# Decay tables of a linear-attention kernel: computed in its prologue, or brought in ready from memory

## The chip, the cores and the metric

One Trainium2 chip. The program runs on all 8 cores, each with its own inputs and its own copy of the work; nothing is exchanged between cores. The metric is the device time of the slowest core in microseconds (us); lower is better. In the profile the engines are PE (matmul; PEld is its weight load), DVE (the vector engine), ACT (the scalar engine), POOL (GpSimd) and SP (the engine that only issues transfers). L followed by a number is a line of the kernel before.

## The reference

Four sequences of 4096 tokens with 2048 features go through one layer. Its attention is linear attention with a decay per head (16 heads of 128 features), computed in chunks of 128 tokens, beside a gated feed-forward part with integer weights.

```python
slopes = [start ** (i + 1) for i in range(16)]      # start = 2 ** -0.5
lam = exp(-slopes); pos = arange(128)
decay_q = lam[:, None] ** (pos + 1.0)
decay_k = lam[:, None] ** (127.0 - pos)
diff = pos[:, None] - pos[None, :]
dmask = where(diff >= 0, lam ** maximum(diff, 0.0), 0.0)
lam_c = lam ** 128
# for each chunk:
inter = (q * decay_q) @ S
intra = ((q @ k.T) * dmask) @ v
S = lam_c * S + (k * decay_k).T @ v
# layer:
xn = layernorm(x)
out = x + attn(xn) @ w_out.T + b_out + ffn(xn)
# ffn: silu(xn @ Wg.T) * (xn @ Wu.T) @ Wd.T, with W = (Wq - 128) * scale
```

The tables decay_q, decay_k, dmask and lam_c depend on no input; they are constants of the layer.

## The kernel before

Each core takes one half (2048 tokens) of one of the four sequences. Core c works on sequence c // 2; the state S that enters the second half is found by running keys and values of the first half too, so every core does the same work, and a column of ones or zeros (`mcol`) drops that state on the cores of the first halves.

The order of the work is written out by hand. A small class, `Planner`, collects every operation in program order with the buffers that it reads and writes, and `finalize` turns the dependencies into semaphore waits. Each engine runs its own list in order. There are three transfer queues: `syncq` (issued by SP), `gq` (issued by POOL) and `scq` (issued by ACT). A wait that the Planner finds stands ahead of the instruction, so what is behind it on the same engine waits too. All that the prologue touches is tracked as one buffer, `C`: any prologue instruction that reads or writes `C` waits for the last writer of `C` on every other engine, whichever tile that was.

The stages are these.

- P0, the prologue (L345 to L442): small inputs are loaded, and tables are built. `dkh` is decay_k as a column per head, `dqf` is decay_q spread over all 128 partitions, `dmaskT` is the transposed decay mask of all heads, `lamcr` is lam_c spread over the partitions, and `dscr` is the feed-forward scale spread over the partitions. A row of 2048 numbers is spread over the partitions by four matmuls of 512 columns with a column of ones, `onesf`, and each is evicted from the same PSUM tile before the next may start.
- P1a (L444 to L511): layer norm of the first half. Sixteen tiles of 128 tokens are loaded into `xtile` and `ap8` in turn (L453), and summed on DVE (L456) and ACT (L462). Then come the square root (L483), a second load of each tile (L493), the normalization (L498), transposes on PE (L505) and copies into `big8`. Between the tiles an item of P3b is done: 128 rows of the down weights `dT` are loaded on the POOL queue, rescaled on DVE (L622, L625) and stored (L628).
- P1b: keys and values of the first half (L554) from slabs of `wqkvT`.
- P2, P1c, P3: layer norm of the second half, the state of the first half, and queries, keys and values of the second.
- P4: the attention chunks and the output projection. It uses the tables.
- P5 and P6: the feed-forward part.

In the prologue of before, SP issues nine loads (L346 to L362). Two of them, `diffcT` and `causT` (64 KB each), go into corners of `xtile` and `ap8`, the two tiles that the layer norm loads into next. POOL issues the load of `identb` (L364) only when all nine have landed, since they all write `C`. DVE's first instruction (L366) waits for `identb` in turn. Then come L366 to L369 (four memsets), L370 to L378 (square root of the squared slopes, exponentials for `dkh` and `l16`), L381 to L389 (slopes spread over partitions, into `t1`), L392 to L400 (times the position difference, exponential, times the causal mask, into `dmaskT`), L405 to L415 (the row for `dqf`: product, exponential, spread), L418 to L426 (`lamcr`) and L429 to L435 (`dscr`). After that POOL loads the biases and issues the first load of `dT`.

```python
P.op("dve", lambda: nc.vector.memset(onesf[:], 1.0), reads=[C], writes=[C])
P.dma("gq", lambda: nc.gpsimd.dma_start(out=identb[:], in_=identf), writes=[C])
```

## Time and profile before

| what | us |
|---|---|
| median of the two timed runs | 7263.82 |
| the two timed runs | 6863.43 and 7664.22 |
| the profiled execution, its own time | 6841.51 |
| its span, from the first to the last instruction of the slowest core (core 4) | 6839.9 |
| spans of all eight cores in it | 6796.5 to 6839.9 |

The profile page and the views are of core 4 of the profiled execution. Its own time is 1.6 us more than its span. It stands 22 us below the lower of the two timed runs and 422 us below their median; the two timed runs of the same program lie 801 us apart.

### The profile page before, as it was taken

To read this page: it belongs to the slowest core of one execution; us is meant where nothing else is said; L and a number is where in the kernel's file an instruction comes from. 1 tells how busy PE (TensorE), PEld (TensorE's weight loads), DVE (VectorE), ACT (ScalarE), POOL (GpSimd) and SP (SyncE) were. 2 spreads that over 40 slices of the span, in tenths; PEclk is the share of its full clock that TensorE was granted. 3 is DMA by queue.
4 is the path that set the end of the run, shared out by engine and by line. 5 is a ranking of instruction groups with operands and counts; after the bars stand their busy time and mean duration, and the time that the engine had idled before them with its cause. 6 is when DMAs were issued, how large, how long until landed. Compare 5 with 4: busy or idle time off the path is not lost.

```text
span 6839.9 us, 55375 instructions; the slowest of 8 cores (6796.5 to 6839.9 us)
## 1 busy us (share of the span) xinstructions
PE 4827.5 (71%) x21154; PEld 1987.7 (29%) x21154; DVE 1052.9 (15%) x983; ACT 684.8 (10%) x1019; POOL 355.1 (5%) x497
## 2 busy tenths in 40 slices
PE   1168880158888806776888888888888777777777
PEld 0123330123333303333333333333333322222222
DVE  3410004450000023342000000000000000000001
ACT  2001112001111100010111111111111100000000
POOL 0000000000000000000000000000000010000000
PEclk9999995569999957777999999999999988888888
DMA  3542235732222352113344444433344388788887
GB/s 115 157 92 63 63 66 183 200 92 66 65 67 63 80 119 72 67 71 90 45 46 47 46 47 46 46 45 46 42 47 46 69 252 257 251 254 256 255 259 245
DMA packets 577492, 758.86 MB, mean 111 GB/s; under 512 B 285893, under 2 KB 466390, under 8 KB 560598
## 3 DMA queue, kind: packets, MB, share of 16 engines
q0 software_dynamic: 354288, 293.68, 26.0%
q1 hardware_dynamic: 128600, 310.62, 14.0%
q10 hardware_dynamic: 94352, 151.03, 6.0%
q8 instruction: 179, 2.93, 0.2%
q14 instruction: 73, 0.60, 0.0%
HBM read 755.29 MB, written 150.99 MB: 132 GB/s over the span
## 4 chain that ended last, share of the span: by engine, by line
issue 38%; PEld 22%; DMA 16%; PEldq 12%; DVE 8%; SPq 2%; ACT 1%; another core or an unknown queue 0%; DVEq 0%; ACTq 0%; POOL 0%; POOLq 0%
PEldq L175 11%; PEld PA L554 6%; PEld PA L837 5%; DMA attnsb<-dT 5%; PEld PB L845 4%; DMA wstream<-wqkvT 2%; DMA wd_s<-attnsb 2%; DVE attnsb L625 2%; DVE wstream L824 1%; SPq L926 1%; DMA kc<-wd_s 1%; PEldq L171 1%; PEld PD L913 1%; PEld PC L913 1%; PEld PC L785 1%
## 5 line engine op out<-in xcount | busy, mean ns | idle before, releaser
L554 PE MATMUL PA<-wstream,big 128*128 128x512 bf16 x5120 | 1222.4, 392 | 275.6 <-DMA wstream<-wqkvT 201.4
L837 PE MATMUL PA<-big,wstream 128*128 128x512 bf16 x4096 | 992.8, 398 | 287.5 <-DVE wstream L824 237.1
L845 PE MATMUL PB<-big,wstream 128*128 128x512 bf16 x4096 | 925.0, 379 | 66.6 <-issue 66.5
L554 PEld LDWEIGHTS PA<-wstream,big 128*128 128x128 bf16 x5120 | 487.3, 100 | 945.5 <-issue 452.9
L837 PEld LDWEIGHTS PA<-big,wstream 128*128 128x128 bf16 x4096 | 398.7, 101 | 881.4 <-issue 497.6
L845 PEld LDWEIGHTS PB<-big,wstream 128*128 128x128 bf16 x4096 | 382.2, 97 | 609.4 <-issue 185.5
L864 DVE TENSOR_TENSOR stg<-sg,uu 128x512 bf16<-128x512 bf16 x256 | 109.0, 426 | 2031.6 <-ACT uu L859 2031.6
L564 ACT CAST stg<-PA 128x512 bf16<-128x512 f32 x320 | 186.6, 585 | 1962.5 <-PEq L175 1391.4
L622 DVE TENSOR_SCALAR attnsb<-attnsb 128x2048 bf16<-128x2048 bf16 x64 | 44.4, 694 | 1740.5 <-DMA attnsb<-dT 1740.5
L785 PE MATMUL PC<-big,attnsb 128*128 128x512 bf16 x1024 | 256.5, 408 | 55.2 <-DMA big<-woutT 26.7
L854 ACT ACTIVATE sg<-PA,gssb 128x512 bf16<-128x512 f32 x256 | 175.9, 687 | 1061.8 <-PEq L175 1017.6
L505 PE MATMUL PT<-identb,qch 128*128 128x128 bf16 x256 | 32.7, 308 | 330.2 <-DVE qch L498 328.9
L859 ACT ACTIVATE uu<-PB,ussb 128x512 bf16<-128x512 f32 x256 | 175.9, 687 | 814.5 <-PEq L175 814.5
L913 PE MATMUL PA<-vc,big 128*128 128x512 bf16 x256 | 79.2, 391 | 158.0 <-DMA big<-hsi_s 125.7
L938 DVE COPY t<-PA 128x1024 f32<-128x1024 f32 x8 | 9.8, 1224 | 1112.5 <-PEq L175 1112.5
L812 POOL DMA_DIRECT2D wstream<-gT x64 | 73.0, 1141 | 1887.5 <-PEq L175 1855.4
L785 PEld LDWEIGHTS PC<-big,attnsb 128*128 128x128 bf16 x1024 | 100.9, 103 | 195.5 <-issue 104.3
L505 PE MATMUL PT<-identb,kpc 128*128 128x128 bf16 x256 | 32.7, 309 | 170.2 <-DVE kpc L498 168.9
L625 DVE TENSOR_TENSOR attnsb<-attnsb,dscr 128x2048 bf16<-128x2048 bf16 x64 | 146.7, 2292 | 6.8 <-DVE attnsb L622 0.2
L913 PE MATMUL PA<-kc,big 128*128 128x512 bf16 x256 | 78.8, 390 | 90.8 <-DMA kc<-wd_s 62.7
L559 PE MATMUL PA<-rowpool,onesb 1*128 1x512 bf16 x320 | 124.5, 389 | 1.6
L715 PE MATMUL PT<-identb,qch 128*128 128x128 bf16 x128 | 13.4, 268 | 157.5 <-DVE kfm L708 155.7
(144 smaller groups left out, 3224.1 us busy)
## 6 DMA issues: line engine op xcount, KB each, us to landing
vc<-wd_s POOLq DMA_DIRECT2D x128, 512.0 KB, 5.1
kpc<-wd_s POOLq DMA_DIRECT2D x128, 512.0 KB, 5.0
kc<-wd_s SPq DMA_DIRECT2D x128, 512.0 KB, 5.0
kfm<-wd_s SPq DMA_DIRECT2D x128, 512.0 KB, 5.0
wstream<-wqkvT POOLq DMA_DIRECT2D x40, 1024.0 KB, 12.5
attnsb<-dT POOLq DMA_DIRECT2D x64, 512.0 KB, 6.9
wd_s<-attnsb ACTq DMA_DIRECT2D x64, 512.0 KB, 2.7
xtile<-xm SPq DMA_DIRECT2D x32, 1024.0 KB, 7.4
```

The source lines that it names most:

```text
L175: eng.drain(fusable=False).then_inc(inc_sem, inc)
L554: nc.tensor.matmul(pav, big8v[:, hch, tc * 128:(tc + 1) * 128], wsv[:, hch, :], start=(hch == 0), stop=False),
L559: P.op("pe", lambda fcol=fcol, pav=pav: nc.tensor.matmul(pav, onesb[:, 0:128], bqkv_bf[:, fcol * FC:(fcol + 1) * FC], start=False, stop=True),
L564: P.op("act", lambda tci=tci, pav=pav: nc.scalar.copy(stg[:, tci * FC:(tci + 1) * FC], pav), reads=[pab], writes=[hb])
L625: P.op("dve", lambda: nc.vector.tensor_tensor(attnsb[:, 0:D], attnsb[:, 0:D], dscr[:, 0:D], ALU.mult), reads=[C, B["attnsb"]], writes=[B[" ...
L785: nc.tensor.matmul(PCt[:, fsub * FC:(fsub + 1) * FC], attnsb[:, dch * 128:(dch + 1) * 128], wov[:, dch, fo:fo + FC], start=(dch == 0), sto ...
L837: nc.tensor.matmul(pav, wstream[:, goff + hch * 128: goff + (hch + 1) * 128], big8v[:, hch, tb * FC:(tb + 1) * FC], start=(hch == 0), stop ...
L845: nc.tensor.matmul(pbv, wstream[:, uoff + hch * 128: uoff + (hch + 1) * 128], big8v[:, hch, tb * FC:(tb + 1) * FC], start=(hch == 0), stop ...
L854: nc.scalar.activation(sg[:, tpar * FC:(tpar + 1) * FC], pav, AF.Silu, scale=gssb[:, ib:ib + 1]),
L859: nc.scalar.activation(uu[:, tpar * FC:(tpar + 1) * FC], pbv, AF.Copy, scale=ussb[:, ib:ib + 1]),
L864: P.op("dve", lambda tb=tb, tpar=tpar: nc.vector.tensor_tensor(stg[:, tb * FC:(tb + 1) * FC], sg[:, tpar * FC:(tpar + 1) * FC], uu[:, tpar ...
L913: po=po, wdst=wdst, slab=slab: nc.tensor.matmul(pst[:, po:po + FC], slab[:, ib, tcs * 128:(tcs + 1) * 128], wdst[:, fq * FC:(fq + 1) * FC] ...
```

## The change

The four tables are no longer computed by the kernel. They come in as four inputs, `dkh_in` (128x16), `dqf_in` (1x2048), `dmaskT_in` (128x2048, float32, 1 MB) and `lamc_in` (1x16), in place of five (`slope_sq`, `posp1t`, `poskr`, `diffcT`, `causT`). The numbers are bit patterns written into the source. `dkh` and `l16` are loaded into their own tiles; `dqf_in` goes into the row `rowB`, which is then spread as before; `dmaskT_in` goes into `t1`, and one DVE instruction copies it to bfloat16. The square root, the exponentials, the spreading of the slopes and the three products are gone. The spreading of `dqf`, `lamcr` and `dscr` is as it was. Nothing after the prologue is changed.

```diff
-    slope_sq = inp("slope_sq", [1, H])
-    posp1t = inp("posp1t", [1, H * CH])
-    poskr = inp("poskr", [1, 128])
-    diffcT = inp("diffcT", [128, 128])
-    causT = inp("causT", [128, 128])
+    dkh_in = inp("dkh_in", [128, H])
+    dqf_in = inp("dqf_in", [1, H * CH])
+    dmaskT_in = inp("dmaskT_in", [128, H * CH])
+    lamc_in = inp("lamc_in", [1, H])
...
-        P.dma("syncq", lambda: nc.sync.dma_start(out=slp[:], in_=slope_sq),
+        P.dma("syncq", lambda: nc.sync.dma_start(out=dkh[:], in_=dkh_in),
               writes=[C])
         P.dma("syncq", lambda: nc.sync.dma_start(out=dscr[0:1, :], in_=dsc),
               writes=[C])
-        P.dma("syncq", lambda: nc.sync.dma_start(out=xtile[0:128, 0:128],
-                                                 in_=diffcT),
-              writes=[C, B["xt0"]])
-        P.dma("syncq", lambda: nc.sync.dma_start(out=ap8[0:128, 0:128],
-                                                 in_=causT),
-              writes=[C, *AP8])
-        P.dma("syncq", lambda: nc.sync.dma_start(out=rowA[:, 0:128], in_=poskr),
+        P.dma("syncq", lambda: nc.sync.dma_start(out=t1[:], in_=dmaskT_in),
+              writes=[C, B["t1"]])
+        P.dma("syncq", lambda: nc.sync.dma_start(out=rowB[:, 0:D], in_=dqf_in),
               writes=[C])
-        P.dma("syncq", lambda: nc.sync.dma_start(out=rowB[:, 0:D], in_=posp1t),
+        P.dma("syncq", lambda: nc.sync.dma_start(out=l16[:], in_=lamc_in),
               writes=[C])
...
-        P.op("act", lambda: nc.scalar.activation(slp[:], slp[:], AF.Sqrt),
-             reads=[C], writes=[C])
...
-        P.op("act", lambda: nc.scalar.activation(rowB[:, 0:D], rowB[:, 0:D],
-                                                 AF.Exp, scale=-1.0),
-             reads=[C], writes=[C])
+        P.op("dve", lambda: nc.vector.tensor_copy(dmaskT[:], t1[:]),
+             reads=[C, B["t1"]], writes=[C])
```

The second "..." of the diff stands for all of L370 to L408, which go.

The order of the instructions moves at two places. On DVE, in the prologue, between the four memsets and the first layer-norm sum (`t` is the tile `t1`, `l` is `l16`, `ap` is `ap8`). Before:

```order
L369 MEMSET epsc 128x1
L381 COPY rowAB<-slp 1x2048
L389 COPY t<-PA 128x512 x4
L392 TENSOR_TENSOR t<-xtile,t 128x2048
L400 TENSOR_TENSOR dmaskT<-t,ap 128x2048
L405 TENSOR_TENSOR rowAB<-rowAB 1x2048
L415 CAST dqf<-PA 128x512 x4
L418 COPY rowAB<-l 1x2048
L426 COPY lamcr<-PA 128x512 x4
L429 COPY rowAB<-dscr 1x2048
L435 COPY dscr<-PA 128x512 x4
L456 TENSOR_REDUCE st<-xtile 128x1
```

The same place on DVE after the change (its lines are those of the changed kernel):

```order
L625 MEMSET epsc 128x1
L626 CAST dmaskT<-t 128x2048
L632 CAST dqf<-PA 128x512 x4
L635 COPY rowAB<-l 1x2048
L643 COPY lamcr<-PA 128x512 x4
L646 COPY rowAB<-dscr 1x2048
L652 COPY dscr<-PA 128x512 x4
L673 TENSOR_REDUCE st<-xtile 128x1
```

Eight DVE instructions between the memset of `epsc` and the first cast into `dqf` have become one.

The second place is SP's list at the end of the prologue's loads, where the layer norm's loads of `xp` follow. Before:

```order
L350 DMA xtile<-diffcT 128x128
L353 DMA ap<-causT 128x128
L356 DMA rowAB<-poskr 1x128
L358 DMA rowAB<-posp1t 1x2048
L360 DMA gssb<-gs 128x64
L361 DMA ussb<-us 128x64
L362 DMA mcol<-maskc 128x1
L453 DMA xtile<-xp 128x2048 [waits sem_dve]
L453 DMA ap<-xp 128x2048 [waits sem_dve]
L453 DMA xtile<-xp 128x2048 [waits sem_dve,sem_act]
```

The same place on SP after the change:

```order
L610 DMA t<-dmaskT_in 128x2048
L612 DMA rowAB<-dqf_in 1x2048
L614 DMA l<-lamc_in 1x16
L616 DMA gssb<-gs 128x64
L617 DMA ussb<-us 128x64
L618 DMA mcol<-maskc 128x1
L670 DMA xtile<-xp 128x2048
L670 DMA ap<-xp 128x2048
L670 DMA xtile<-xp 128x2048 [waits sem_dve,sem_act]
```

The 1 MB load stands where `diffcT` and `causT` stood, and the first two loads of `xp` no longer wait for DVE.

## Rows read from the trace of the kernel before

**Rows 1.** The page, its first line and the engines of the chain that ended last.

```profile
span 6839.9 us, 55375 instructions; the slowest of 8 cores (6796.5 to 6839.9 us)
...
issue 38%; PEld 22%; DMA 16%; PEldq 12%; DVE 8%; SPq 2%; ACT 1%; another core or an unknown queue 0%; DVEq 0%; ACTq 0%; POOL 0%; POOLq 0%
```

**Rows 2.** Windows of core 4: engine busy us, granted clock, DMA share, GB/s.

```profile
0.00:80.75 80.75, 33.23 (x34) 8.45 (x34) 23.92 (x27) 7.00 (x7) 0.86 (x5) 1.00 0.11 29
...
166.00:382.00 216.00, 32.69 (x256) 24.71 (x256) 90.31 (x82) 1.60 (x2) 9.71 (x17) 1.00 0.59 160
1040.00:1320.00 280.00, 33.55 (x264) 25.51 (x264) 124.25 (x101) 31.53 (x57) 9.70 (x17) 0.50 0.59 174
...
1440.00:1460.00 20.00, 9.88 (x50) 5.21 (x51) 18.20 (x14) 0.00 (x0) 0.00 (x0) 0.56 0.06 21
1460.00:1480.00 20.00, 19.07 (x84) 7.71 (x82) 0.00 (x0) 2.92 (x5) 0.00 (x0) 1.00 0.14 53
```

**Rows 3.** Timeline, first loads and memsets: start us, us, engine, line [idle before].

```profile
4.10 0.43 SPq L362 DMA_DIRECT2D mcol<-maskc  x1
7.29 0.66 POOL L364 DMA_DIRECT2D identb<-identf  x1 [6.59 <-DMA mcol<-maskc]
9.64 0.17 DVE L366 MEMSET onesf<- 1x128 f32 x1 [9.64 <-DMA identb<-identf]
...
12.61 0.06 DVE L369 MEMSET epsc<- 128x1 f32 x1
```

**Rows 4.** Timeline, core 4, part of what the change removes.

```profile
12.75 1.28 ACT L370 ACT_TABLE_LOAD   x1 [12.75 <-DVE epsc L369]
14.04 0.21 ACT L370 ACTIVATE slp<-slp 1x16 f32<-1x16 f32 x1
...
17.03 1.22 DVE L381 COPY rowAB<-slp 1x2048 f32<-1x2048 f32 x1 [4.36 <-ACT l L378]
...
18.50 2.04 PE L386 MATMUL PA<-rowAB,onesf 1*128 1x512 f32 x2 [3.52 <-DVE rowAB L381]
...
39.81 1.91 ACT L408 ACTIVATE rowAB<-rowAB 1x2048 f32<-1x2048 f32 x1 [4.93 <-DVE rowAB L405]
```

**Rows 5.** Timeline, core 4, the start and the end of what stays.

```profile
41.83 0.49 PEld L412 LDWEIGHTS PA<-rowAB,onesf 1*128 1x128 f32 x2 [13.85 <-issue]
...
80.14 0.69 DVE L435 COPY dscr<-PA 128x512 f32<-128x512 f32 x1 [2.31 <-PEq L175]
80.75 2.27 DVE L456 TENSOR_REDUCE st<-xtile 128x1 f32<-128x2048 f32 x1
```

**Rows 6.** The first two loads of xp: issue on the timeline, then landing times by tile (xtile, ap) up to 60 us.

```profile
32.85 0.33 SPq L453 DMA_DIRECT2D xtile<-xp  x1
...
37.35 0.33 SPq L453 DMA_DIRECT2D ap<-xp  x1
...
DMA to landing us min/median/max: 1.8/3.6/5.3
...
DMA to landing us min/median/max: 3.7/4.8/5.8
```

**Rows 7.** Chain of work in order of time, the third load of xp: start us, us.

```profile
85.59 7.55 DMA xtile<-xp
```

**Rows 8.** Groups by line and shape, 0 to 400 us: DVE prices near the new cast.

```profile
L498 DVE TENSOR_SCALAR qch<-xtile,st 128x2048 bf16<-128x2048 f32 x8 | 10.7, 1342 | 0.1
...
L400 DVE TENSOR_TENSOR dmaskT<-t,ap 128x2048 bf16<-128x2048 f32 x1 | 2.3, 2293 | 2.2 <-ACT t L397 2.2
L429 DVE COPY rowAB<-dscr 1x2048 f32<-1x2048 f32 x1 | 1.2, 1216 | 0.1
```

**Rows 9.** Groups by line on ACT: the table load of the layer norm.

```profile
L483 ACT ACT_TABLE_LOAD x1 | 1.3, 1283 | 1.7 <-DVE st L481 1.7
```

**Rows 10.** Spans and granted clock, core 0.

```profile
core 0: 6796.5 us, clock 0.887
```

**Rows 11.** Waits on PE, core 4: us in total, times, longest.

```profile
PE PA L554 <- DMA wstream<-wqkvT: 201.4, 38, 16.0
```

More of the change, by code:

```diff
@@ L22 @@
+_LAMC_U32 = np.array([0x00000000,0x114b4ed1,0x1ed189cc,0x28642341,0x2f23c596,0x33f1aaeb,0x374cc1e4,0x39afe10d,0x3b64f2db,0x3c960a98,0x3d72189e,0x3e0a954b,0x3e78f377,0x3ebc5ad9,0x3efc73ac,0x3f1b45a8], dtype=np.uint32)
 SERIAL_PHASES = set(
@@ L369, in build_program @@
         P.op("dve", lambda: nc.vector.memset(epsc[:], float(EPS)), writes=[C])
-        P.op("act", lambda: nc.scalar.activation(slp[:], slp[:], AF.Sqrt),
-             reads=[C], writes=[C])
-        P.op("pe", lambda: nc.tensor.matmul(PCt[:, 0:H], rowA[:, 0:128], slp[:],
-                                            start=True, stop=True),
-             reads=[C], writes=[B["PC0"], C])
-        P.op("act", lambda: nc.scalar.activation(dkh[:], PCt[:, 0:H], AF.Exp,
-                                                 scale=-1.0),
-             reads=[C], writes=[C])
@@ L378, in build_program @@
-        P.op("act", lambda: nc.scalar.activation(l16[:], slp[:], AF.Exp,
-                                                 scale=-float(CH)),
-             reads=[C], writes=[C])
-        P.op("dve", lambda: nc.vector.tensor_copy(
-            rowA[:, 0:D].rearrange("o (h c) -> o h c", h=H),
-            slp[:].unsqueeze(2).broadcast_to([1, H, CH])),
-            reads=[C], writes=[C])
-        for i in range(D // FC):
-            P.op("pe", lambda i=i: nc.tensor.matmul(
-                PAt[:, 0:FC], onesf[:], rowA[:, i * FC:(i + 1) * FC],
-                start=True, stop=True), reads=[C], writes=[B["PA0"], C])
-            P.op("dve", lambda i=i: nc.vector.tensor_copy(
-                t1[:, i * FC:(i + 1) * FC], PAt[:, 0:FC]),
-                reads=[C], writes=[B["t1"], C])
@@ L392, in build_program @@
-        P.op("dve", lambda: nc.vector.tensor_tensor(
-            t1[:].rearrange("p (h c) -> p h c", h=H),
-            xtile[0:128, 0:128].unsqueeze(1).broadcast_to([128, H, CH]),
-            t1[:].rearrange("p (h c) -> p h c", h=H), ALU.mult),
-            reads=[C, B["t1"], B["xt0"]], writes=[B["t1"], C])
-        P.op("act", lambda: nc.scalar.activation(t1[:], t1[:], AF.Exp,
-                                                 scale=-1.0),
-             reads=[C, B["t1"]], writes=[B["t1"], C])
@@ L966, in _get_program, with _decay_tables @@
     return _CACHE[key]
-def make_const_inputs(D, H):
-    pos = np.arange(CH, dtype=np.float32)
-    return dict(
-        slope_sq=np.ldexp(np.ones(H, np.float32), -(np.arange(H) + 1)).reshape(1, H),
-        posp1t=np.tile(pos + 1.0, H).reshape(1, H * CH).astype(np.float32),
-        poskr=(CH - 1.0 - pos).reshape(1, CH).astype(np.float32),
-        diffcT=np.maximum(pos[None, :] - pos[:, None], 0.0).astype(np.float32),
-        causT=(pos[None, :] >= pos[:, None]).astype(np.float32),
+def _decay_tables(H):
+    if H == 16:
+        lamn = _LAMN_U32.view(np.float32)
+        lamc = _LAMC_U32.view(np.float32)
+    else:
+        slopes = (2.0 ** (-(np.arange(H) + 1) / 2.0)).astype(np.float32)
+        lam64 = np.exp(-slopes.astype(np.float64)).astype(np.float32).astype(np.float64)
+        lamn = (lam64[:, None] ** np.arange(129)).astype(np.float32)
+        lamc = np.ascontiguousarray(lamn[:, 128])
+    return lamn, lamc
+def make_const_inputs(D, H):
+    pos = np.arange(CH)
+    lamn, lamc = _decay_tables(H)
+    dmt = np.where(pos[None, :] >= pos[:, None],
+                   lamn[:, np.maximum(pos[None, :] - pos[:, None], 0)],
+                   np.float32(0))
+    return dict(
+        dkh_in=np.ascontiguousarray(lamn[:, 127 - pos].T),
+        dqf_in=np.ascontiguousarray(lamn[:, 1:129].reshape(1, H * CH)),
+        dmaskT_in=np.ascontiguousarray(
+            np.transpose(dmt, (1, 0, 2)).reshape(128, H * CH)),
+        lamc_in=np.ascontiguousarray(lamc.reshape(1, H)),
         identf=np.eye(128, dtype=np.float32),
```

270 lines of the change are left out of this document (260 added, 10 removed).

## The prediction

> **What bounds the kernel now.** I read the page first. The span is 6839.9 us, and the chain that ended last is a mix: PE issue and weight loads, transfers 16%, DVE 8% [rows 1]. No engine bounds the whole, so the change has to be priced in its own stage, the prologue. The windows put that at 80.75 us, 1.2% of the span; in it PE is busy for 33 us, DVE for 24, ACT for 7, and the transfer engines for 11% [rows 2]. Nothing is full, so I went to the timeline, where the reader is to see a single thread of hand-overs. DVE starts at 9.64 us, when `identb` has landed, and is through the memsets at 12.67 [rows 3]. Then ACT, PE and DVE take turns, each waiting for the one before, until ACT ends its last exponential at 41.72 [rows 4]. From 41.83 the three remaining rows are spread, with the last eviction at 80.14, and the first sum of the layer norm starts at 80.75 [rows 5]. That instruction shows no idle time ahead of it. Its tile of `xp` was issued at 32.85 and landed within 5.3 us, the next one at 37.35 and within 5.8 us [rows 6], so both tiles had been ready since about 43 us. The prologue itself, and not the loads, sets when the layer norm starts, and a microsecond taken from the thread is a microsecond for all that follows on this core.
>
> **What is removed.** From the start of the first memset (9.64) to the first weight load for `dqf` (41.83) the thread takes 32.19 us [rows 3, 5]. Of this the memsets stay: 9.64 to 12.67, 3.03 us. After them the changed kernel has one cast of `t1` into `dmaskT`, and then the hand-over to PE. The hand-over is 0.25 us, from the end of L381 at 17.03 + 1.22 = 18.25 to the matmul at 18.50 [rows 4]; the gap ahead of the cast is about 0.1.
>
> The cast is not in the trace. The nearest row is L498, which also reads 128x2048 float32 from SBUF and writes bfloat16, at 1.34 us; a float32 copy of 2048 columns is 1.22, and the two-input L400 with the same output is 2.29 [rows 8]. I take 1.3, with 1.2 and 2.3 as the ends. So the new stretch is 3.03 + 0.1 + 1.3 + 0.25 = 4.7 us, and 32.2 - 4.7 = 27.5 us go. The 38.9 us from 41.83 to 80.75 (twelve rounds of matmul and eviction, and two copies of a row) stay, since the same instructions wait for each other in the same way.
>
> **What is added: a later start.** Everything in front of 9.64 us is a wait for loads, and there the change adds two things. First, 1 MB for `dmaskT_in` is third in SP's queue, ahead of `mcol`, whose landing POOL awaits. A 1 MB load took 5.3 us from issue to landing with nothing beside it [rows 6], where the small `identb` needed 2.35 from its issue at 7.29 to DVE's start at 9.64 [rows 3]. The difference, 3.0 us, is what moving the megabyte takes, and I add it to the landing of `mcol`. The two loads of 64 KB that go make up for a few tenths at most; I leave them out. The lower end is 1 us (the last small load lands only at about 7 us in any case [rows 3], and the megabyte could move between them), the upper 5.3.
>
> Second, the first two loads of `xp` no longer wait for DVE. SP issues them right behind `mcol`, at about 4.5 us instead of 32.85 and 37.35, so 2 MB are on the way when `identb` is wanted. Alone `identb` took 2.35. What a load pays beside another stream is seen in the third load of `xp`, 7.55 us [rows 7] against 5.3 alone [rows 6], which is 2.2 more. I add 2.2. The lower end is 0; the upper is `identb` behind all of both loads, 43.15 - 32.85 = 10.3 us less the 2 of fixed time, so 8. The start moves by 3.0 + 2.2 = 5.2 us, between 1 and 13, to about 14.8. On this the profile is thin. The Trainium skill ("DMA: Bandwidth & Descriptors", Queues, rings and completion order) says that a DMA engine goes round between the queues it has work for, one packet each; by that `identb`, on POOL's queue, would pass between the rows of `xp` and not behind them. No row here shows a small load beside two large ones, so the upper end stays.
>
> **The table load.** ACT's first instruction is now the Square of the layer norm (L462). In before, its functions were set up by then: there is a table load of 1.28 us ahead of L370 [rows 4] and another ahead of L483 [rows 9], and none ahead of L462. In the changed kernel one has to stand ahead of the first Square, which lies on the chain, since the third load of `xp` waits for ACT to let go of `xtile`. I count 1.3 us. The lower end is 0 (the set that it loads may serve L483 too, whose own load then goes); the upper is 1.3. The trace shows the load and nothing behind it: 12.75 + 1.28 = 14.03, and the ACTIVATE starts at 14.04 [rows 4]. The Trainium skill ("ScalarE: Activation LUTs", What ACT_TABLE_LOAD costs) gives 2.66 us for a switch, a drain included; by the page this term would be 1.4 more and the saving 19.4, but the row goes ahead of it.
>
> **The sum.** 27.5 - 5.2 - 1.3 = 21.0 us. The ends are 27.5 + 0.1 - 1 - 0 = 26.6 and 27.5 - 1.0 - 13 - 1.3 = 12.2. The first load of `dT` and the biases wait for the last eviction into `dscr` and shift with it; the rest of the program keeps its order. So the profiled execution's own time, 6841.5, becomes 6820.5, which is 0.3% less. That is far inside the 2% (137 us) that a measurement of this kernel can tell from no change.
>
> How this stands to the times shown: the profiled execution lies 22 us under the lower timed run (6863) and 422 under the median of the two (7264). The two runs of one program differ by 801 us, and nothing in the profile tells what made one of them longer. The sum holds for an execution like the profiled one; my upper end has to leave room for a median of one such time and one like 7664, (6842 + 7643) / 2 = 7243.
>
> **The rivals.**
>
> *The time is given back before the end.* The saving is 21 us on each core, while the cores of one execution already end 43 us apart with the same work, core 0 at 6796.5 [rows 10] and core 4 at 6839.9 [rows 1], and the metric takes the last. What follows is full of waits for transfers (a transfer share of 0.59 from 166 to 382 us [rows 2]), and a core that meets another core's traffic there could lose the gain. Against it: all cores are shifted alike, so nobody's traffic moves against the others'. It would give 6835 to 6845.
>
> *Slower than before, through the slabs of `wqkvT`.* PE waits for these slabs 38 times, 201.4 us in total [rows 11]. All cores load them in the same stretches, and how the cores then stand to each other, and where the arrays lie in memory (a 1 MB input is new, five small ones are gone), may shift how fast they land. One slab wait is 201.4 / 38 = 5.3 us; the rival decides when the waits become longer by 21 / 201.4 = 10%, and at 20% longer it costs 40 us and gives 6841.5 - 21 + 40 = 6861. For it: core 0 and core 4 differ by 43 us with identical programs. Against: no step of the change touches a slab.
>
> *Slower through the clock.* The granted clock reads 1.00 (2.4 GHz) in P1a with PE busy for 33 of 216 us, and 0.50 (1.2 GHz) in the second layer norm with 34 of 280 [rows 2]. So the clock's level there isn't set by the work of that stage alone, and the change takes 10 of 34 matmul pieces out of what came before. If it were low when P1b starts, the first slab's groups of matmuls would run at half speed until it rises. Where the matmuls of P3 begin, at about 1440 us, it reads 0.56 for 20 us and then 1.00 [rows 2], so it costs some 10 us and leaves half of the gain: 6831. The Trainium skill ("TensorE: Matmul & The Clock Gate", What's actually happening) has the low level as the state of an idle PE; by that the 1.00 of an almost idle P1a is odd, and the trace does not agree.
>
> *The start costs the whole gain.* Were `identb` and the megabyte at both upper ends, 12 us of gain would be left, 6829. That is within my own range, and no other side.
>
> *The change doesn't do what it says.* The order shows that the instructions are gone from the engines, so the thread must get shorter; I give this nothing.
>
> **How the numbers follow.** The forecast (10 to 27 us less) gets 0.70, the gain given back 0.13, slower through slabs 0.10, the clock 0.05, and 0.02 is for more than I see. The likeliest own range is 6800 to 6855: 6820 with the ends of the sum, -6 and +9, and about 15 us each way for how the last core falls, a third of the 43 between cores [rows 10]. The range that I give reaches from 6795 to 7255, since the time beside it may be a median that holds a run like the longer of the two. No case here comes near 137 us by itself: same 0.94. For faster I leave 0.03 and for slower 0.03, both for unseen effects on placement.
>
> **What would show it.** Right: DVE's first memset starts at 12 to 17 us, the cast takes 1.2 to 1.4, the first matmul for `dqf` comes 4.7 us after the first memset, the first layer-norm sum starts at 58 to 61 (80.75 - 22.3 = 58.4) without idle time for its tile, and one table load stands ahead of the first Square. The second load of the layer norm's tiles and the first matmul of P1b then come about 21 us earlier. Wrong in the added part: a first memset after 20 us. Wrong in the premise: a first sum that waits for `xp`. Wrong downstream: the first sum comes 22 us early and the span is not shorter; the windows by stage and the spans of the cores would tell where it went.

## The result and the profile after

| | before | changed |
|---|---|---|
| median of the timed runs | 6995.98 us (28 runs) | 6955.83 us (29 runs) |
| lowest | 6844.41 | 6816.18 |
| profiled execution, own time | 6841.51 | 6819.64 |
| span of its slowest core | 6839.9 | 6818.1 |

The ratio of the changed kernel to before is 0.9946, with a 95% interval of 0.992 to 0.9971. That is 37 us less (20 to 55), well inside the 2% below which this measurement calls two kernels the same. The profiled execution is 21.9 us shorter, where the sum said 21.0. In many executions of either kernel one die runs at a lower granted clock for a time; the medians hold such executions, the ratio leaves them out, and where I speak of the "mean core" below, it is the mean span of the cores on dies whose four cores all show a clock of 0.882 or more, with its standard error.

The first line of the page and the engines of the chain, after:

```profile
span 6818.1 us, 55287 instructions; the slowest of 8 cores (6775.5 to 6818.1 us)
...
issue 38%; PEld 22%; DMA 17%; PEldq 12%; DVE 8%; SPq 2%; ACT 1%; another core or an unknown queue 0%; DVEq 0%; ACTq 0%; POOL 0%; POOLq 0%
```

The shares are those of [rows 1] but for DMA, 17% after 16%; the prologue is too short to show here. The timeline of the changed kernel's slowest core (core 3), the first 21 us; columns are start, us, engine, line, and in brackets the idle time before:

```profile
1.98 0.35 SPq L610 DMA_DIRECT2D t<-dmaskT_in  x1
...
4.77 0.61 SPq L618 DMA_DIRECT2D mcol<-maskc  x1
5.42 0.43 SPq L670 DMA_DIRECT2D xtile<-xp  x1
5.90 0.43 SPq L670 DMA_DIRECT2D ap<-xp  x1
11.35 0.66 POOL L620 DMA_DIRECT2D identb<-identf  x1 [10.65 <-DMA mcol<-maskc]
17.11 0.17 DVE L622 MEMSET onesf<- 1x128 f32 x1 [17.11 <-DMA identb<-identf]
...
20.08 0.06 DVE L625 MEMSET epsc<- 128x1 f32 x1
20.24 1.23 DVE L626 CAST dmaskT<-t 128x2048 bf16<-128x2048 f32 x1
21.58 0.50 PEld L629 LDWEIGHTS PA<-rowAB,onesf 1*128 1x128 f32 x2 [21.58 <-issue]
```

The first memset has moved from 9.64 [rows 3] to 17.11, and the two idle times in brackets say by what: POOL waited for `mcol` until 11.35 instead of 7.29, and DVE for `identb` another 5.8 us instead of 2.35. From the memset to the first weight load are 4.47 us, where before took 32.19 [rows 3, 5]. The cast takes 1.23.

The end of the prologue and the start of the layer norm, same core:

```profile
60.46 2.27 DVE L673 TENSOR_REDUCE st<-xtile 128x1 f32<-128x2048 f32 x1
...
62.81 1.28 ACT L679 ACT_TABLE_LOAD   x1 [62.81 <-DVE st L673]
64.11 1.03 ACT L679 ACTIVATE PC<-xtile 128x1024 f32<-128x1024 f32 x1
```

The first sum has no idle time ahead of it, as in [rows 5]: its tile was there. The table load stands ahead of the first Square. The groups by line on ACT show where the other table loads of [rows 4, 9] have gone; these two are all that there are, and the layer norm's square root has none of its own:

```profile
L679 ACT ACT_TABLE_LOAD x1 | 1.3, 1283 | 62.8 <-DVE st L673 62.8
L1071 ACT ACT_TABLE_LOAD x1 | 1.3, 1283 | 62.9 <-PEq L437 62.9
```

In before that square root does have one. It counts wherever a time is taken "from the square root": the first thing on that line of before is the table load, 1.3 us ahead of the square root itself (timeline of before, core 4):

```profile
166.31 1.28 ACT L483 ACT_TABLE_LOAD   x1 [1.75 <-DVE st L481]
167.60 0.32 ACT L483 ACTIVATE st<-st,epsc 128x16 f32<-128x16 f32 x1
```

The expectations below give 165 to 166 us for before's square root, and stretches of 213 us from there; those count from the table load. My own numbers count from the square root itself in every kernel, which takes 1.3 off each stretch measured in a kernel with before's prologue.

How the gain travels, as the median over the eight cores of the first start of a line in either trace, in us:

| | before | changed | difference |
|---|---|---|---|
| first memset | 9.7 | 16.6 | +7.0 |
| first weight load for `dqf` | 41.9 | 21.1 | -20.8 |
| first layer-norm sum | 80.8 | 60.0 | -20.8 |
| square root of P1a | 166.4 | 144.1 | -22.3 |
| first matmul of P1b | 378.6 | 354.1 | -24.5 |
| first matmul of P1c | 1304.7 | 1280.9 | -23.8 |
| first transpose of P4 | 2378.5 | 2355.2 | -23.3 |
| first matmul of P5 | 3192.1 | 3179.9 | -12.2 |
| end | 6815.2 | 6808.1 | -7.1 |

The prologue's 21 us are on all cores and go through the first stages whole. From P5 on the two traces can no longer be compared at this size: the cores of one trace end 43 us apart. So one pair of traces can't say what reaches the end, and the ratio alone has an interval of 35 us. Two questions were left to the runs: does a microsecond of the prologue reach the end, and is there anything beside it.

### The profile page after: what moved, and what is told of

Its sections match the earlier page's. It is cut to its first block, busy times and chain, and to the rows that moved or that the text cites. A ratio compares the mean times of both kernels' runs of the same rounds, so it can differ in the third digit from the quotient of the medians.

```text
span 6818.1 us, 55287 instructions; the slowest of 8 cores (6775.5 to 6818.1 us)
## 1 busy us (share of the span) xinstructions
PE 4817.0 (71%) x21144; PEld 1983.9 (29%) x21144; DVE 1040.3 (15%) x976; ACT 678.2 (10%) x1012; POOL 354.9 (5%) x497
## 4 chain that ended last, share of the span: by engine, by line
issue 38%; PEld 22%; DMA 17%; PEldq 12%; DVE 8%; SPq 2%; ACT 1%; another core or an unknown queue 0%; DVEq 0%; ACTq 0%; POOL 0%; POOLq 0%
PEldq L437 11%; DMA attnsb<-dT 6%; PEld PA L771 6%; PEld PA L1054 5%; PEld PB L1062 4%; DVE attnsb L842 2%; DMA wd_s<-attnsb 2%; DMA wstream<-wqkvT 2%; DMA kc<-wd_s 1%; DVE wstream L1041 1%; SPq L1143 1%; PEldq L433 1%; PEld PC L1002 1%; PEld PD L1130 1%; PEld PC L1130 1%
## 5 line engine op out<-in xcount | busy, mean ns | idle before, releaser
L771 PE MATMUL PA<-wstream,big 128*128 128x512 bf16 x5120 | 1217.5, 391 | 274.1 <-DMA wstream<-wqkvT 198.8
```

The costliest lines, as they stand in the source:

```text
L771: nc.tensor.matmul(pav, big8v[:, hch, tc * 128:(tc + 1) * 128], wsv[:, hch, :], start=(hch == 0), stop=False),
```

## Experiments

Ratios and mean cores are compared with before on the same chip. First three kernels that change the prologue's length, and one for its start (hold_x), on one chip (23 runs of before, mean core 6813.7 +- 1.9).

**delay10.** The changed kernel with filler, so that it is as long in the prologue as before.

```diff
         P.op("dve", lambda: nc.vector.memset(epsc[:], float(EPS)), writes=[C])
+        for _ in range(10):
+            P.op("dve", lambda: nc.vector.memset(t1b[:], 0.0),
+                 reads=[B["t1bB"]], writes=[B["t1bB"]])
```

> The changed kernel with ten memsets of an unused tile between the memset of epsc and the cast into dmaskT, each about 2.15 us from start to start (1.76 busy and a wait of 0.38 on the one before), so 21.5 us. The first layer-norm sum should start at 60.0 + 21.5 = 81.5 us (median of cores), where before has 80.8. Theory A (the prologue's length passes whole to the end, and nothing else of the change counts): ratio to before 1.000, within 0.998 to 1.002. Rival B (of the 37 us that the fast runs gained, only 21 are the prologue, and the other 16 come from something else in the changed program, such as where its inputs lie): ratio 0.9977. Rival C (shifts are absorbed later): 0.9946, like the change itself.

The memsets came every 2.33 us and not every 2.15, since each waits 0.56 for the one before; the timeline of its core 2:

```profile
24.34 1.76 DVE L627 MEMSET t1b<- 128x2048 f32 x1 [0.56 <-DVE t1b L627]
...
40.62 1.76 DVE L627 MEMSET t1b<- 128x2048 f32 x1 [0.56 <-DVE t1b L627]
42.30 1.16 DVE L629 CAST dmaskT<-t 128x2048 bf16<-128x2048 f32 x1
...
82.10 2.28 DVE L676 TENSOR_REDUCE st<-xtile 128x1 f32<-128x2048 f32 x1
```

First sum at 82.1 (median), 1.3 later than in before; square root at 165.1, 1.3 earlier than before's 166.4. Ratio to before 0.9966 (0.9924 to 1.0007); mean core 6810.8 +- 2.4, that is 2.9 +- 3.1 under before. The gain is gone once the prologue is long again: C falls, and B, which wanted 16 us, lies four standard errors off.

**delay47.** The same with `range(47)`.

> The same with 47 memsets, 101 us. First sum at 161 us. Theory A: 80 us more than before, ratio 1.0117 (6946 against 6866). Rival B: 1.0093. Rival C: under 1.005; what the prologue takes would be hidden by waits that come later.

First sum at 168.2, square root at 252.4, 86.0 later than in before. Ratio 1.0142 (1.0037 to 1.0248), from eight runs; mean core 6899.6 +- 3.5, 85.9 +- 4.0 over before. What the prologue takes, the kernel takes.

**best.** The prologue off the path. The core of the edit:

```diff
+        P.op("act", lambda: nc.scalar.activation(warm[:], epsc[:], AF.Sqrt),
+             reads=[B["eps"]], writes=[B["warm"]])
+        P.dma("scq", lambda: nc.scalar.dma_start(
+            out=dscr[:], in_=dsc.broadcast_to([128, D])), writes=[B["dsB"]])
+        P.dma("gq", lambda: nc.gpsimd.dma_start(out=dmaskT[:], in_=dmaskT_in),
+              writes=[B["kd"]])
+        P.dma("gq", lambda: nc.gpsimd.dma_start(
+            out=dqf[:], in_=dqf_in.broadcast_to([128, D])),
+            writes=[B["kd"]])
...
-        for i in range(D // FC):
-            P.op("pe", lambda i=i: nc.tensor.matmul(
-                PAt[:, 0:FC], onesf[:], rowB[:, i * FC:(i + 1) * FC],
-                start=True, stop=True), reads=[C], writes=[B["PA0"], C])
```

> The rest of the prologue taken off the path: the rows for dqf, lamcr and dscr are spread over the partitions by transfers that read the row 128 times (lamc_in becomes a row of 2048), dmaskT is cast by its transfer, identb and the tables have their own buffers in the Planner, and a square root of one column on ACT brings its table load forward. The layer norm then waits only for its own first tile: issued at about 1.5 us, 5.3 to 9 us to landing beside the tables, first sum at 8 to 11 us. Theory A: 71 us less than before, ratio 0.9897, and 50 less than the changed kernel. Rival B: 0.9874. Rival C, or the tables' 4 MB slowing the first tiles of the layer norm: 0.993 or more.

First sum at 12.4 us, square root at 102.2, 64.2 before the 166.4 of before. Ratio 0.9904 (0.9848 to 0.9959); mean core 6751.5 +- 2.4, 62.2 +- 3.1 under before. The start was later than forecast, and from the first sum to the square root it took 89.8 us and not 84; the tables move beside its tiles, and best2 below tries whether that is why. The timeline of its core 2:

```profile
1.50 0.42 SPq L647 DMA_DIRECT2D xtile<-xp  x1
...
12.63 2.29 DVE L650 TENSOR_REDUCE st<-xtile 128x1 f32<-128x2048 f32 x1 [8.74 <-DMA xtile<-xp]
```

A tile that lands in 5.3 us with nothing beside it [rows 6] took 11 here. By the square root the three kernels read -1.3, +86.0 and -64.2 against mean cores of -2.9, +85.9 and -62.2, each with 3 to 4 either way: a microsecond for a microsecond.

**hold_x.** Which load makes the start late?

```diff
-        P.op("dve", lambda: nc.vector.memset(epsc[:], float(EPS)), writes=[C])
+        P.op("dve", lambda: nc.vector.memset(epsc[:], float(EPS)),
+             writes=[C, B["xt0"], *AP8])
```

> The changed kernel with the first two loads of xp held until DVE's four memsets are through, so that identb has no large load beside it; the mask's 1 MB stays third in SP's queue. In the changed kernel the first memset starts at 16.6 us (median of cores), 7.0 later than in before. Theory A (3.0 for the megabyte, the rest for the loads of xp): first memset at 12.6 to 13.6. Rival D (the megabyte alone does it): 16 or more. Rival E (the loads of xp alone): about 10. The first sum should shift by the same.

```profile
9.26 0.66 POOL L620 DMA_DIRECT2D identb<-identf  x1 [8.56 <-DMA mcol<-maskc]
11.54 0.17 DVE L622 MEMSET onesf<- 1x128 f32 x1 [11.54 <-DMA identb<-identf]
...
14.66 0.33 SPq L671 DMA_DIRECT2D xtile<-xp  x1
```

These are rows of its core 4. First memset at 11.55 (median of cores; 16.26 and 15.93 in delay10 and delay47 on the same chip), first sum at 54.9 and still without idle time. That is earlier than the 12.6 to 13.6 of theory A and later than the 10 of rival E; both kinds of load count, with more of it on `xp` than expected. So the loads of `xp`, sent some 28 us early, cost 4.4 to 4.7 us on this chip and brought nothing. `identb` is back at 2.28 us from issue to use, which is 3.3 of it. The rest is `mcol`: POOL, which waits for it, could issue `identb` at 9.2 us here (median of cores) and at 10.6 in delay10.

**mask_late** (on another chip, as is ident_free). Both kinds of load behind the memsets.

```diff
-        P.dma("syncq", lambda: nc.sync.dma_start(out=t1[:], in_=dmaskT_in),
-              writes=[C, B["t1"]])
...
+        P.dma("syncq", lambda: nc.sync.dma_start(out=t1[:], in_=dmaskT_in),
+              reads=[B["xt0"]], writes=[B["t1"]])
         P.op("dve", lambda: nc.vector.tensor_copy(dmaskT[:], t1[:]),
```

> The changed kernel with the loads of xp and the load of the mask both issued only when DVE's four memsets are through. Theory A: nothing large is in front of identb, so the first memset starts where it does in before, at 9.6 us; the cast then waits for the mask, about 13 + 5.5 = 18.5, so the first sum gains nothing against holding xp alone. Rival: the start stays later than 10.5, which would mean that something other than the two loads delays it.

First memset at 8.69, 1.0 earlier than in before, where 9.6 was expected. Seven loads stand ahead of `identb` instead of nine, none of 64 KB; which of the two does it isn't separated, but before with one load of 32 KB less (before_lane8 below) starts at 9.0. Against hold_x, and across two chips, the megabyte costs 11.55 - 8.69 = 2.9 us. First sum at 58.0: the cast now waits for the mask, as expected.

**ident_free.** `identb` awaited only by the transposes.

```diff
-        P.dma("gq", lambda: nc.gpsimd.dma_start(out=identb[:], in_=identf),
-              writes=[C])
...
+        P.dma("gq", lambda: nc.gpsimd.dma_start(out=identb[:], in_=identf),
+              writes=[B["identB"]])
```

> The changed kernel with identb in a buffer of its own, issued first and awaited only by the transposes. The first memset then waits for SP's loads alone, and mcol landed at about 10.7 us in the changed kernel. Theory A: first memset at 10.5 to 11.5, 5.5 earlier than in the changed kernel, and first sum at 54 to 55 instead of 60.0. Rival (the loads of xp hold up mcol as well, since they are in the same queue): a later start than 12.

First memset at 10.8 and first sum at 53.8, 6.2 earlier than in the changed kernel. The rival's mark of 12 isn't reached, but the loads of `xp` do hold up `mcol` by something, though they are behind it in the same queue: it landed at 10.7 us here, at 10.0 in delay10 and at 8.6 in hold_x (medians of cores; the last two on one chip). And `identb`, now the first load that POOL issues, at 1.6 us, took 5.2 to 8.1 us to land. Issuing it first did not make it quick; it costs nothing because nothing in the prologue waits for it.

**change_again** and **best2**, on another chip (17 runs of before, mean core 6819.8 +- 2.2). best2 is best with the loads of the tables moved:

```diff
+                if slot0 == 0 and tc == 8:
+                    P.dma("scq", lambda: nc.scalar.dma_start(
+                        out=dscr[:], in_=dsc.broadcast_to([128, D])), writes=[B["dsB"]])
...
+        P.dma("gq", lambda: nc.gpsimd.dma_start(
+            out=lamcr[:], in_=lamcr_in.broadcast_to([128, D])),
+            writes=[B["kd"]])
         PHASE("P2")
```

> The changed kernel once more, beside before on one chip. Theory A (the gain is the prologue's 21 us): ratio 0.9969. Rival B (the 37 us of the first comparison are real, and 16 of them come from outside the prologue): 0.9946. The ratio alone may not tell these apart, so the spans of the cores whose die ran at its usual clock are read too: A 21 us between the means of before and of this, B 37.

Ratio 0.995 (0.9925 to 0.9975). Mean core 6790.6 +- 2.6, 29.2 +- 3.4 under before. That lies 2.4 standard errors from A and 2.3 from B's 37, so neither; something beside the prologue was to be looked for.

> The version with the prologue off the path, but its tables loaded where nothing waits for transfers: dscr in the middle of the first layer norm's sums, the others at the end of P1b, behind the last slab on POOL's queue. In the earlier form the first sum started at 12.4 us and the layer norm's square root came at 102.2, 89.8 later, where it takes 84 in before and in the changed kernel. Here the first sum should start at 7 to 9 us and the square root come at 91 to 94, so 50 us before the changed kernel's 144.1 and 10 before the earlier form's. Theory A: 73 us less than before, ratio 0.9893. Rival (what is put off is paid where it is put, in P1b or P2): the square root comes early and the span is as in the earlier form, ratio 0.9904 or more.

First sum at 8.8 us, square root at 95.4, later than the 91 to 94 expected, first matmul of P1b at 303.1 against best's 312.5. Its eight runs give no ratio. Its mean core, from 20 cores, is 6749.3 +- 4.3, 70.5 +- 4.9 under before, where best had 62.2 +- 3.1. The square root says that 7 us are gained, and not 10; whether they reach the end isn't settled by these runs.

**before_again** and **before_extra**, on a third chip. In the traces of the stages one stretch stood out: from the square root to the first matmul of P1b. before_extra keeps before's prologue and adds an input of 1 MB.

```diff
+        P.dma("gq", lambda: nc.gpsimd.dma_start(out=t1b[:], in_=mask_in),
+              writes=[B["t1bB"]])
         P.op("dve", lambda: nc.vector.memset(onesf[:], 1.0), reads=[C], writes=[C])
```

> The kernel before against itself, as the measure of what a comparison gives where nothing is changed. Ratio 1.000 within 0.9975 to 1.0025. Its trace is a second one of before: from the layer norm's square root to the first matmul of P1b the first trace took 213.4 us (median of cores), with dT's loads landing in 5.6 us, where six kernels with the new inputs took 205.5 to 210.0 and 5.2. If that is the program, it comes again (212 to 215); if it was that execution, it does not (under 210).

> The kernel before, all of its prologue kept, with one more input of 1 MB that POOL loads behind identb into a tile unused until P4; nothing waits for it. First layer-norm sum at 80.8 us as in before. Theory B' (a new 1 MB input changes how the transfers after the prologue run, and that gives 5 to 15 us): the stretch from the square root to P1b's first matmul takes 205 to 210 us, ratio 0.998 to 0.9985, and the mean core is 5 us or more below before. Theory A (only the prologue's length counts): 213 us if before_again has that too, ratio 1.000.

before_again: ratio 0.9997 (0.996 to 1.0034), stretch 212.6 us (213.9 as its expectation counts). Its mean core is 6830.5 +- 2.8, against 6826.4 +- 1.9 for the runs of before beside it: the same kernel against itself is 4.1 +- 3.4 us apart, which is the measure for the differences below. before_extra: 1.0034 (0.9988 to 1.008), stretch 211.6, mean core 6822.9 +- 2.7. An added input doesn't shorten it, and before has it twice.

**after_lane9** and **before_lane8**, on a further chip, change the count of loads on SP's queue ahead of the layer norm.

```diff
+        P.dma("syncq", lambda: nc.sync.dma_start(out=epsc[:], in_=maskc),
+              writes=[C])
```

```diff
-        P.dma("syncq", lambda: nc.sync.dma_start(out=gssb[:], in_=gs), writes=[C])
...
+        P.dma("syncq", lambda: nc.sync.dma_start(out=gssb[:], in_=gs), writes=[C])
         PHASE("P2")
```

> What is open: from the first layer norm's square root to the first matmul of P1b, three traces with before's prologue take 213.0 to 213.9 us (median of cores), seven with the new one 205.5 to 210.3, whatever the prologue's length. 
> The same from the other side: the kernel before with the load of gssb moved from the prologue to the end of P1b, so that eight loads stand ahead of the layer norm. Theory L: 205 to 210 us in that stretch. Otherwise: 212 or more, as in before, and the cause lies elsewhere (the five small inputs, their places in memory, or the code).

The stretch took 205.7 and 202.9 us (204.2 as the expectation counts). The first contradicts theory L, the second agrees with it. No plain before had been traced on that chip, so the chip could be the cause too.

**change_third** and **before_third**, the two kernels unchanged on one chip.

> The changed kernel a third time, with a trace of before from the same chip beside it. Theory A: in both traces the stretch from the square root to P1b's first matmul is alike (within 4 us), and the mean core at its usual clock is 21 us below before, the ratio near 0.997. Rival B: the stretch is 5 us or more shorter here than in before, and the mean core gains 29 us or more, ratio 0.995 or less.

> The kernel before, for its trace on the same chip as the changed one. First sum at 80.8 us, square root at 165 to 166. Theory A': the stretch to P1b's first matmul takes what it takes in change_third on this chip, within 4 us. Rival B: 5 us or more longer. Its own ratio 1.000.

Ratios 0.9979 (0.9935 to 1.0022) and 0.9993 (0.9955 to 1.0031). Mean cores 6798.8 +- 2.8 and 6825.0 +- 3.0, against 6823.9 +- 2.1 for the runs of before beside them: a gain of 25.1 +- 3.5. The stretch took 208.6 and 210.2 us, so by its 4 us mark A holds; the mean core lies between A and B.

**p_before, p_lane8, p_change, p_delay10**, four traces more on that same chip. (The first expectation speaks of five traces of before on other chips. There were four, and one of them, before_third, was on this chip.)

> Traces of four kernels on one chip, for the stretch from the square root to P1b's first matmul alone (median of cores). Before, where five traces on other chips gave 211.5 to 213.9.

> before_lane8 again. Theory L (nine loads ahead of the layer norm make the stretch longer, eight do not): 5 us or more under p_before. Otherwise within 3 us of it, and its 204 us of the other chip was the chip's or that execution's.

> The changed kernel. Theory A (only the prologue's length counts): within 4 us of p_before. Rival B: 5 us or more under it.

> The changed kernel with before's prologue length. As p_change within 3 us by either; if it goes with p_before and not with p_change, the stretch depends on when it starts.

The stretch, median of the cores, with the two parts that POOL's issue of the first slab of `wqkvT` divides it into (the other traces are in the text):

| | square root to slab's issue | from there to first matmul | stretch |
|---|---|---|---|
| p_before | 200.5 | 13.6 | 214.6 |
| before_third | 198.2 | 12.7 | 210.2 |
| p_lane8 | 196.8 | 12.4 | 209.3 |
| p_change | 193.7 | 13.3 | 207.4 |
| p_delay10 | 193.1 | 12.8 | 206.4 |

By the marks set ahead, p_change is more than 5 us under p_before (rival B), p_delay10 within 3 of p_change, and p_lane8 5.3 under p_before, which is what theory L asked for. Five traces with before's prologue, on at least two chips, give 210.2 to 214.6, 212.2 on average; thirteen of the changed kernel and its variants, on at least five chips, 205.5 to 210.3, 207.5 on average. So some 5 us go with the program and not with the chip. The two ranges touch, the kernel before alone gave 210.2 and 214.6 on one chip, and the cores of a single trace lie 10 to 21 us apart, so no single pair shows it. It isn't the start either, since p_delay10 starts when p_before does and goes with p_change. Nor is it the work of the old prologue or the new input: before_lane8 and p_lane8 compute the tables as before does and give 202.9 and 209.3. The transfers of core 1 in the stretch, p_before first and p_change behind it (KB of each, and the median us to landing):

```profile
attnsb<-dT POOLq DMA_DIRECT2D x15, 512.0 KB, 7.0
xtile<-xp SPq DMA_DIRECT2D x7, 1024.0 KB, 6.9
```

```profile
attnsb<-dT POOLq DMA_DIRECT2D x15, 512.0 KB, 6.6
xtile<-xp SPq DMA_DIRECT2D x7, 1024.0 KB, 5.2
```

The same instructions wait for the same loads, and the loads land a little faster. This core shows more of it than most. Over all loads of `dT` in the stretch, the mean time to landing (median of cores) is 6.6 to 6.9 us in the five traces of before's prologue and 6.2 to 6.6 in the thirteen others, 0.3 apart on average; some sixteen rounds of that are the 5 us. Why they land faster is open: before_lane8 has one small load less in the prologue and goes with the short ones, after_lane9 has one more and stays short.

## Why the prediction was right or wrong

The step of the prediction that failed is the one from the difference to the time: "the profiled execution's own time, 6841.5, becomes 6820.5", with 6820 then given as the likeliest, to stand beside a median of 7264. The base was wrong for that. The difference was nearly right, with two of its terms mis-sized. In order:

*The premise* held. The prologue alone sets when the layer norm starts, the first sum had no idle time in either kernel, and delay10, delay47 and best show that its length passes to the end one for one, within 3 to 4 us.

*What is removed* was right to a few tenths. 27.5 us forecast; 32.19 - 4.47 = 27.7 measured. The cast was taken at 1.3 and took 1.23, the float32 copy's row and not the two-input one of [rows 8].

*The later start* was mis-sized in one of its two terms. The megabyte at 3.0 us measured 2.9 (hold_x against mask_late); the small loads that I left out give 1.0 back. The loads of `xp`, where I took 2.2 from a load beside another stream [rows 7], cost 4.4 and 4.7 (delay47 and delay10 against hold_x) to 5.1 (the changed kernel, on another chip): 3.3 by `identb` itself and the rest by `mcol`, which I had not counted. Sum of the start: 7.0 for 5.2. What I had put at the far end, `identb` behind all of both loads, is what the landings show, with less left to wait for than the 8 us that I allowed: the megabyte had held `identb` back already, to 11.35 us, and by then a third of `xp` was through (1.45 of its 2.1 MB moved later). These are the landings of core 3 of the changed kernel (KB, us to landing):

```profile
xtile<-xp SPq DMA_DIRECT2D x1, 1024.0 KB, 8.8
ap<-xp SPq DMA_DIRECT2D x1, 1024.0 KB, 10.9
...
identb<-identf POOLq DMA_DIRECT2D x1, 32.0 KB, 5.6
```

The second load of `xp` ends at 5.90 + 10.9 = 16.8 us, and `identb` at 11.35 + 5.6 = 17.0; on all eight cores it landed 0.15 to 0.19 us behind that load. The trace also has the transfers of each queue. These are core 3's (packets, MB, share of the 16 engines; q1 is SP's queue and q0 POOL's), first from 11.35 to 15 us, then from 15 to 16:

```profile
q1 hardware_dynamic: 164, 1.21, 98.2%
...
q1 hardware_dynamic: 40, 0.23, 55.2%
q0 software_dynamic: 100, 0.02, 24.3%
```

So the data of `identb` was late, and not only the report of it: none of its 144 packets moved before 15 us on this core. On the eight cores the first moved 3.0 to 3.8 us after the issue, where in before it was 1.3 to 1.4, they were spread over 1.4 to 2.3 us instead of 0.5 to 0.7, and the landing came 0.3 to 0.4 us behind the last of them, as in before (0.3). The Trainium skill ("DMA: Bandwidth & Descriptors", Queues, rings and completion order) has two sentences that bear on this. By the turn-taking between queues, which the prediction used, `identb` would pass between the rows of `xp`; here both queues move in the same microsecond only at the end of `xp`, and 3 us went by before it. The same section also says, of the queues of SP and ACT, that a DMA's semaphore increment is ordered behind every earlier write of its DMA engine, whichever queue it came from. The order of the two landings fits that, but the wait doesn't need it, since the packets were late themselves. Why they were isn't shown.

*The table load* was counted wrongly. It stands where I said, at 1.28 us, but the set that it loads serves the square root too, whose own load [rows 9] is gone, and that one stood on the path as well. That was the lower end, 0. From the first sum to the square root the slowest core takes 84.0 us after 86.9, by the windows of before's core 4 and the changed kernel's core 3 (busy us of each engine, granted clock, DMA share, GB/s):

```profile
80.75:167.60 86.85, 0.00 (x0) 0.00 (x0) 37.49 (x22) 38.03 (x65) 1.54 (x3) 1.00 0.61 193
60.46:144.50 84.04, 0.00 (x0) 0.00 (x0) 37.49 (x22) 38.04 (x65) 1.54 (x3) 1.00 0.58 195
```

The medians over the cores are 85.6 in before and 83.9 here, each with one table load in it. The work is the same, so the 1.7 us are waits; on these two cores the third tile's sum starts 12.6 us after the first in before and 11.9 here, though the table load holds back the load of that tile. Why it lands sooner isn't shown. ACT began its Square 0.02 us behind the table load, so the 2.66 us that the Trainium skill gives for a switch ("ScalarE: Activation LUTs", What ACT_TABLE_LOAD costs) did not show. (With it my sum gives 19.6, and not the 19.4 that I wrote.)

So the sum comes near by luck as much as by reading. At the first sum it had 22.3 us and 20.8 were measured, since the later start was taken 1.8 too small and the removed part 0.2 too small; at the square root it had 21.0 and 22.3 were measured.

*"The rest of the program keeps its order"* was true. Whether it also keeps its time is open. The gain on the mean core is 29.2 +- 3.4 and 25.1 +- 3.5 us in two pairs, 27 +- 2.4 together, and the ratios say 37, 34 and 14, each with 17 us or more either way. The prologue and the sums give 22 to 24 of it by the square root. The last part of P1a is another 5 us shorter, on loads that the change doesn't touch, and 22 + 5 would be the 27. But delay10, delay47 and best have that short stretch too (205.5, 208.4 and 210.3), and their mean cores follow the square root with nothing left over for it: -2.9 for -1.3, +85.9 for +86.0, -62.2 for -64.2. With before against itself 4.1 apart, the 22 are shown and the 5 are not shown to reach the end. I had looked for such an effect as a loss, in the slabs of `wqkvT`, and priced nothing on the side of a gain.

*The time itself* is the failed step. The forecast of 6820 us was right for the profiled execution (6819.64) and for the fastest runs (from 6816.18), and wrong as a time to be put beside the medians, which are 6955.83 here and 6995.98 for before. I started from 6841.5, which 28 runs now show to be under the lowest timed run of before (6844.41), and took 0.3% off it. Read against the 7264 shown, that was a forecast of 6% less, and against the 6996 of the 28 runs 2.5%, where 0.54% was measured. The range held the median only because I had let it reach to a median of one short and one long run. The two runs shown, 801 us apart, were no basis for a time at all, and the difference, 21 us, was the number to forecast.

*The rivals.* The gain was not given back. The slabs did not get slower: their waits on the slowest core total 198.8 us after 201.4 [rows 11]. This is PE's line of the page, with the wait at its end:

```profile
L771 PE MATMUL PA<-wstream,big 128*128 128x512 bf16 x5120 | 1217.5, 391 | 274.1 <-DMA wstream<-wqkvT 198.8
```

The clock's rival rested on a misreading. I took the 1.00 of P1a in [rows 2] for the clock's level. In both kernels the first entry of the clock in a core's trace comes only at 347 to 398 us, and the views print 1.00 for all that is ahead of it. The transposes tell the level: in before, core 4, they take as long in P1a (166 to 380 us, first line) as in the second layer norm (1040 to 1320, second line), where the clock reads 0.50:

```profile
L505 PE MATMUL PT<-identb,kpc 128*128 128x128 bf16 x128 | 16.4, 309 | 86.9 <-DVE kpc L498 86.3
L505 PE MATMUL PT<-identb,kpc 128*128 128x128 bf16 x128 | 16.4, 309 | 83.2 <-DVE kpc L498 82.6
```

Transposes of the same shape in P4 (L704) take 219 ns. At the start of P1b the changed kernel's core 3 does 10 matmuls of 512 columns in six microseconds and 25 in the next six; its first clock entry is at 370.5 us:

```profile
364.00:370.00 6.00, 4.37 (x10) 1.32 (x11) 1.00 0.44 79
370.00:376.00 6.00, 5.45 (x25) 2.32 (x24) 1.00 0.31 119
```

So PE was at its low level (1.2 GHz) in P1a in both kernels, with 33 us of busy time in 216 [rows 2]. The state that the rival feared was there before the change, and the change could not bring it about. The Trainium skill's sentence on the idle PE, which I called at odds with the trace ("TensorE: Matmul & The Clock Gate", What's actually happening), agrees with it.

## What to carry to other kernels

Price a prologue by its thread of hand-overs, and read the wait ahead of its first instruction too: bringing constants in from memory saved 27.7 us of computing and paid 7.0 back in a later start, most of it avoidable (holding `xp` back gives 5 us, a buffer of its own for `identb` 6). When a transfer is freed to start earlier, ask which small loads will be under way beside it, and what waits for them; issuing the small one first didn't make it quick, and taking the wait away did. When two kernels are compared from a mark to a mark, see that the mark is the same instruction in both: a table load ahead of it made 5 us look like 6. A clock that reads 1.00 before the first entry of the record says nothing; the matmuls' durations do. Where runs of one program lie hundreds of microseconds apart, forecast and measure differences on one chip, and judge a gain of this size by the mean core, since the slowest core's time alone can't resolve it.

The versions best and best2 are faster than both kernels, at 0.9904 of before for best, where the changed kernel had 0.995 to 0.998 beside its own runs of before.

## What the runs showed of the hardware

- A small load on POOL's queue, issued while 2 MB were under way on SP's, landed with the last of these on all eight cores, 4.9 to 5.9 us after its issue; alone it took 2.1 to 2.3. Its first packet moved 3.0 to 3.8 us after the issue, for 1.3 to 1.4 alone. Issued ahead of 3 MB, in ident_free, it took 5.2 to 8.1.
- ACT's table load took 1.28 us, and the next instruction began 0.01 to 0.02 us behind it, at all places looked at.
- PE ran its transposes at 308 to 309 ns in P1a, where the views print a clock of 1.00 ahead of the first entry, as at 0.50 in the second layer norm.
- The loads of `dT` in the last part of P1a landed 0.3 us sooner on average after another prologue, some 5 us in 210. The cause stays open.
- The chip mattered: before's mean core was 6813.7, 6819.8, 6826.4 and 6823.9 us on four chips, with standard errors of about 2. The range, 13 us, is more than half of the effect studied, so only kernels on one chip can be compared.
